# Attention's output projection, norm and router as jobs among the last exponentials, and the first expert's weight row made on TensorE

### What does this kernel compute?

```python
def _gqa(x, qw, qb, kw, kb, vw, vb, ow, ob):
    B, S, D = x.shape
    q = (x @ qw + qb).reshape(B, S, N_HEADS, HEAD_DIM).transpose(0, 2, 1, 3)
...
    scores = jnp.einsum('bhqd,bhkd->bhqk', q, k) / np.sqrt(HEAD_DIM).astype(np.float32)
    attn = jax.nn.softmax(scores, axis=-1)
    out = jnp.einsum('bhqk,bhkd->bhqd', attn, v)
    out = out.transpose(0, 2, 1, 3).reshape(B, S, D)
    return out @ ow + ob

def _moe(x, gate_w, w1, w2):
...
    logits = x_flat @ gate_w
    probs = jax.nn.sigmoid(logits)
    _, sel = jax.lax.top_k(probs, TOP_K)
    w_topk = jnp.take_along_axis(probs, sel, axis=1)
    w_topk = w_topk / (jnp.sum(w_topk, axis=-1, keepdims=True) + 1e-06)
...
    ranks = jnp.take_along_axis(jnp.cumsum(em, axis=0), flat_sel[:, None], axis=1)[:, 0] - 1
    valid = ranks < capacity
...
src = x + _gqa(x, qw, qb, kw, kb, vw, vb, ow, ob)
src = _rmsnorm(src, norm1_w)
src = src + _moe(src, gate_w, w1, w2)
return _rmsnorm(src, norm2_w)
```

### What was edited?

The output projection ("turn_ao", "ow"), the norm with its transposition ("turn_n") and the logits of chunks 0, 1 and 2 become jobs at set steps of units 14 and 15 (table OUT_AT); those of chunk 3 follow the last unit. Work of ScalarE in them (copying the transposed output, applying the norm, scaling by its weight) goes to VectorE. The last two value multiplications of each unit stand behind the first scores of the unit that follows, in its steps 0 and 1; the "values" job goes from step 3, ahead of the max job, to step 2, behind it. The weight row of expert 0 is no longer loaded from DRAM: 16 matmuls with one column of the identity, broadcast, spread it into PSUM, and ScalarE and VectorE copy two chunks each. The four matmuls that start the experts' sums stand ahead of the routing, and the first-layer products of expert 0 behind the row. The gate is loaded at the start of attention.

```diff
             jobs = []
-            if i == 3 and u:
-                jobs.append(("values", u - 1))
             v, m = u + 1 + (i + EARLY) // UM, (i + EARLY) % UM
...
                 jobs.append(("max", v, m))
+            if i == 2 and u:
+                jobs.append(("values", u - 1))
             if i + EARLY == UM + LATE and u + 1 < NU:
                 jobs.append(("rows", u + 1))
+            if (u, i) in OUT_AT:
+                jobs.append(OUT_AT[u, i])
             return jobs
+
+        OUT_AT = {(NU - 2, 20): ("turn_ao", 0), (NU - 2, 22): ("turn_ao", 1), (NU - 2, 24): ("ow", 0), (NU - 2, 26): ("ow", 1),
+                  (NU - 1, 3): ("turn_n", 0), (NU - 1, 5): ("turn_n", 1), (NU - 1, 6): ("turn_ao", 2), (NU - 1, 8): ("logits", 0),
+                  (NU - 1, 10): ("logits", 1), (NU - 1, 12): ("ow", 2), (NU - 1, 20): ("turn_n", 2), (NU - 1, 24): ("logits", 2)}
+        last_jobs = [("values", NU - 1)] + [(what, NC - 1) for what in ("turn_ao", "ow", "turn_n", "logits")]
...
         job_at = {job: n for n, job in enumerate(first_jobs + [j for u in range(NU) for i in range(UM) for j in ahead(u, i)]
-                                                 + [("values", NU - 1)])}
+                                                 + last_jobs)}
...
                           start=True, stop=True).then_inc(s_mjob, 2)
+            elif what == "turn_ao":
+                pe.wait_ge(s_ao, NU - NC + u + 1)
+                for j, t in enumerate(tiles(u)):
+                    m = pe.transpose(PS[:, b, P * j:P * j + P], AO[:, t, :], ident[:, :])
+                m.then_inc(s_mjob, 2)
+            elif what == "ow":
+                pe.wait_ge(s_atc, u + 1)
+                for j, t in enumerate(tiles(u)):
+                    m = pe.matmul(PS[:, b, P * j:P * j + P], AT[:, P * t:P * t + P], gw["ow"][:, :], start=True, stop=True)
+                m.then_inc(s_mjob, 2)
+            elif what == "turn_n":
+                pe.wait_ge(SM["normed"], upto(2, u))
+                pe.sem_inc(SM["normg"], 1)
+                for j, t in enumerate(tiles(u)):
+                    m = pe.transpose(PS[:, b, P * j:P * j + P], XN[:, t, :], ident[:, :])
+                m.then_inc(s_mjob, 2)
+                pe.sem_inc(SM["turned"], 1)
+            elif what == "logits":
+                pe.wait_ge(R0["s_in"], 16)
+                pe.wait_ge(SM["feat"], upto(2, u))
+                for j, t in enumerate(tiles(u)):
+                    m = pe.matmul(PS[:, b, E0 * j:E0 * j + E0], HT[:, P * t:P * t + P], gate0[:, :], start=True, stop=True)
+                m.then_inc(s_mjob, 2)
             else:
...
                 v.wait_ge(s_nmp, u + 1)
+                v.sem_inc(s_mfree, 1)
+            elif what == "turn_ao":
+                if u == 0:
+                    v.wait_ge(SM["tok"], NC)
+                v.tensor_copy(AT[:, cs(u)], PS[:, b, :]).then_inc(s_atc, 1)
+                v.wait_ge(s_atc, u + 1)
+                v.sem_inc(s_mfree, 1)
+            elif what == "ow":
+                a = ts_(u)
+                chain.link(v.tensor_tensor(Y[:, a, :], PS[:, b, :].rearrange("p (t d) -> p t d", t=TPC),
+                                           gw["ob"][:, :].unsqueeze(1).to_broadcast([P, TPC, D]), ALU.add))
+                v.sem_inc(s_mfree, 1)
+                chain.link(v.tensor_tensor(Y[:, a, :], Y[:, a, :], H[:, a, :], ALU.add))
+                v.sem_inc(s_src, 1)
+                norm_stats(v, chain, SM, Y, u, 1e-6, True)
+                if u != 0:
+                    for c in ((0, 1) if u == 1 else (u,)):
+                        v.wait_ge(SM["rstd"], upto(2, c))
+                        v.tensor_tensor(XN[:, ts_(c), :], Y[:, ts_(c), :], rs[:, ts_(c)].unsqueeze(2).to_broadcast([P, TPC, D]),
+                                        ALU.mult).then_inc(SM["normed"], 1)
+            elif what == "turn_n":
+                v.tensor_scalar(HT[:, cs(u)], PS[:, b, :], gw["n1c"][:, 0:1], None, ALU.mult).then_inc(SM["feat"], 1)
+                v.wait_ge(SM["feat"], upto(2, u))
+                v.sem_inc(s_mfree, 1)
+            elif what == "logits":
+                chain.link(v.tensor_copy(logit0[:, ts_(u), :], PS[:, b, 0:TPC * E0].rearrange("p (t e) -> p t e", e=E0)))
                 v.sem_inc(s_mfree, 1)
...
                         pe_values(pe, u, kt - 1, jj)
-                pe_values(pe, u, NT - 1, 0)
-                pe_values(pe, u, NT - 1, 1)
-            pe_job(pe, ("values", NU - 1))
-
-            pe.wait_ge(s_ao, NU)
-            for c in range(NC):
-                if c >= 2:
-                    pe.wait_ge(s_atc, c - 1)
-                for j, t in enumerate(tiles(c)):
-                    last = pe.transpose(PS[:, c % 2, P * j:P * j + P], AO[:, t, :], ident[:, :])
-                last.then_inc(s_at, 1)
-            for c in range(NC):
-                pe.wait_ge(s_atc, c + 1)
-                if c >= 2:
-                    pe.wait_ge(s_src, c - 1)
-                for j, t in enumerate(tiles(c)):
-                    last = pe.matmul(PS[:, 2 + c % 2, P * j:P * j + P], AT[:, P * t:P * t + P], gw["ow"][:, :], start=True, stop=True)
-                last.then_inc(s_ow, 1)
+                    elif u:
+                        pe_values(pe, u - 1, NT - 1, jj)
+            pe_values(pe, NU - 1, NT - 1, 0)
+            pe_values(pe, NU - 1, NT - 1, 1)
+            for job in last_jobs:
+                pe_job(pe, job)
+            pe.sem_inc(R0["s_mm"], 1)
...
             act_values(a, NU - 1)
-            a.wait_ge(SM["tok"], NC)
-            for c in range(NC):
-                a.wait_ge(s_at, c + 1)
-                a.activation(AT[:, cs(c)], PS[:, c % 2, :], ACT.Copy).then_inc(s_atc, 1)
...
                         v_job(v, chain, job)
-            v_job(v, chain, ("values", NU - 1))
-
-            obr = gw["ob"][:, :].unsqueeze(1).to_broadcast([P, TPC, D])
-            v.wait_ge(SM["tok"], NC)
-            for c in range(NC):
-                v.wait_ge(s_ow, c + 1)
-                chain.link(v.tensor_tensor(Y[:, ts_(c), :], PS[:, 2 + c % 2, :].rearrange("p (t d) -> p t d", t=TPC), obr, ALU.add))
-                last = v.tensor_tensor(Y[:, ts_(c), :], Y[:, ts_(c), :], H[:, ts_(c), :], ALU.add)
-                chain.link(last)
-                v.sem_inc(s_src, 1)
+            for job in last_jobs:
+                v_job(v, chain, job)
...
         def sp_moe0(sp, r):
-            sp.dma_start(r["gate"][:, :], A["L0_ffn_gate_w"]).then_inc(r["s_in"], 16)
             for k in range(2):
...
             sp_weights(sp, r)
-            for k in range(2):
-                sp_row(sp, r, k, k)
+            sp_row(sp, r, 1, 1)
             with sp.Fori(0, E0 // 2 - 1) as i:
...
-        def pe_moe0(pe):
-
-
-            pe.wait_ge(R0["s_pd"], 1)
+        def pe_sums0(pe):
+
             for c in range(NC):
...
             pe.sem_inc(s_hfree, 4)
+
+        def pe_row0(pe, r):
+
+            pe.wait_ge(r["s_pd"], 1)
+            for c in range(NC):
+                for j, t in enumerate(tiles(c)):
+                    last = pe.matmul(PS[:, 4 + c, P * j:P * j + P], ident[:, E0 * t:E0 * t + 1].to_broadcast([P, P]), r["wtT"][:, :],
+                                     start=True, stop=True)
+                last.then_inc(r["s_tr"], 1)
+
+        def act_row0(a, r, c):
+            a.wait_ge(r["s_tr"], 1 + c + 1)
+            a.activation(SB[:, 0, ts_(c), :].rearrange("p t n -> p (t n)"), PS[:, 4 + c, :], ACT.Copy).then_inc(s_sb0[0], 4)
+
+        def v_row0(v, r, c):
+            v.wait_ge(r["s_tr"], 1 + c + 1)
+            v.tensor_copy(SB[:, 0, ts_(c), :].rearrange("p t n -> p (t n)"), PS[:, 4 + c, :]).then_inc(s_sb0[0], 4)
+
+        def pe_moe0(pe):
+
+
+            pe.wait_ge(s_sb0[0], 4 * NC)
             with pe.Fori(0, E0 // 2):
...
             act_gqa(a)
-            for c in range(NC):
-                norm_apply(a, SM, Y, 2, c)
-                norm_feat(a, SM, 2, c, gw["n1c"][:, 0:1], zero1[:, 0:1])
             act_route0(a, R0)
+            for c in (0, 2):
+                act_row0(a, R0, c)
             act_moe0(a)
...
             pe_gqa(pe)
-            for c in range(NC):
-                norm_turn(pe, SM, 2, c, (SM["feat"], NC * 2 + c))
-            pe_router(pe, R0, 3 * NC, 16)
+            pe_sums0(pe)
             pe_route0(pe, R0)
+            pe_row0(pe, R0)
             pe_moe0(pe)
...
             v_gqa(v, chain)
-            for c in range(NC):
-                norm_stats(v, chain, SM, Y, c, 1e-6, True)
             v_route0(v, chain, R0)
+            for c in (1, 3):
+                v_row0(v, R0, c)
             v_moe0(v)
...
             for c in range(NC):
```

More of the change, by code:

```diff
@@ L188, in build @@
         gw.update(norms_w)
+        gate0 = sb("gate0", [P, E0])
+        logit0 = sb("logit0", [P, NT, E0])
         TERMS = ((0, 0), (0, 1), (1, 0), (1, 1), (0, 2), (2, 0), (1, 2))
@@ L787, in build @@
         s_pvc, s_ao = sem("s_pvc"), sem("s_ao")
```

(14 more changed lines are left out.)

### What did one profiled run look like?

The page is one execution under the profiler, slowest core; times in us unless marked ns, Lnnn a source line. Parts: engine busy times, 40 slices in busy tenths (PEclk is TensorE's granted clock), DMA queues, the critical chain, the costliest instruction groups (busy, mean ns, idle before and its releaser), DMA issues.

```text
span 2080.8 us, 28060 instructions
## 1 busy us (share of the span) xinstructions
PE 1735.3 (83%) x10350; PEld 791.3 (38%) x10350; DVE 1350.4 (65%) x2649; ACT 1168.6 (56%) x2128; POOL 289.8 (14%) x384
## 2 busy tenths in 40 slices
PE   5898067799999999999848958999888997399998
PEld 3887064122222222222233423444444443244443
DVE  6998876999999899999043354665566655222222
ACT  5565004388888888888833336665566664222222
POOL 3465002200000000000010020111111111111110
PEclk8999577699999999999969978999999999599999
DMA  1000000212000000000104300000000000122420
GB/s 49 1 1 1 0 1 8 58 19 37 2 2 2 2 2 1 2 2 2 32 12 86 91 16 0 16 16 7 10 16 16 16 0 1 49 37 40 60 54 27
DMA packets 76653, 41.19 MB, mean 20 GB/s; under 512 B 22144, under 2 KB 72832, under 8 KB 76528
## 3 DMA queue, kind: packets, MB, share of 16 engines
q1 hardware_dynamic: 75952, 38.75, 9.5%
q10 hardware_dynamic: 576, 0.79, 0.1%
HBM read 36.17 MB, written 3.15 MB: 19 GB/s over the span
## 4 chain that ended last, share of the span: by engine, by line
PE 54%; DVE 30%; ACT 8%; issue 3%; DMA 3%; POOL 1%; SPq 0%; DVEq 0%; ACTq 0%; POOLq 0%
DVE MX L1097 17%; PE PS L1585 6%; PE PS L1153 5%; PE PS L1591 5%; PE PS L2017 4%; PE PS L2018 4%; PE PS L2027 4%; PE PS L1179 3%; ACT tmpb L1223 3%; PE PS L1536 3%; PE PS L523 3%; DMA SB<-scr_w 3%; PE PS L1555 2%; PE PS L1427 2%; PE PS L1420 2%
## 5 line engine op out<-in xcount | busy, mean ns | idle before, releaser
L1223 ACT ACTIVATE tmpb<-PS 128x512 f32<-128x512 f32 x1024 | 553.9, 595 | 100.3 <-PE PS L1179 83.9
L1097 DVE TENSOR_REDUCE MX<-PS 128x2 f32<-128x1024 f32 x512 | 585.9, 1218 | 33.6 <-PE PS L1079 29.7
L1153 PE MATMUL PS<-tmpb,VS 128*32 128x256 f32 x4096 | 327.8, 395 | 14.0 <-ACT tmpb L1223 6.6
L1079 PE MATMUL PS<-KST,QST 56*128 56x512 bf16 x1024 | 206.5, 402 | 22.2 <-DVE MX L1097 21.1
L1179 PE MATMUL PS<-QST,KST 59*128 59x512 bf16 x1024 | 201.8, 391 | 18.0 <-ACT tmpb L1223 15.8
L2052 DVE TENSOR_TENSOR HG<-HG,PS 128x512 f32<-128x512 f32 (+1 forms) x96 | 65.9, 686 | 199.7 <-PE PS L2018 199.7
L2042 ACT ACTIVATE HG<-PS 128x512 f32<-128x512 f32 (+1 forms) x96 | 57.2, 595 | 208.2 <-PE PS L2017 208.2
L1153 PEld LDWEIGHTS PS<-tmpb,VS 128*32 128x32 f32 x4096 | 82.9, 109 | 177.1 <-issue 83.8
L1179 PEld LDWEIGHTS PS<-QST,KST 59*128 59x128 bf16 x1024 | 49.2, 93 | 240.5 <-ACT tmpb L1223 227.5
L1585 PE MATMUL PS<-X,WF 128*128 128x512 f32 x256 | 128.3, 636 | 4.2 <-ACT X L1730 4.2
L1746 ACT ACTIVATE HF<-PS,CL 128x512 f32<-128x512 f32 x128 | 88.0, 687 | 68.6 <-PE PS L1585 68.6
(11 more groups left out here) (313 smaller groups left out, 2553.3 us busy)
## 6 DMA issues: line engine op xcount, KB each, us to landing
SB<-scr_w SPq DMA_DIRECT2D x16, 1024.0 KB, 15.1
WF<-in_L_attn_Wf SPq DMA_DIRECT2D x16, 256.0 KB, 3.0
QST<-NMP SPq DMA_DIRECT2D x192, 1.0 KB
G<-in_L_ffn_w SPq DMA_DIRECT2D x16, 176.0 KB, 2.4
W<-in_L_ffn_w SPq DMA_DIRECT2D x16, 128.0 KB, 2.1
QST<-scr_q SPq DMA_DIRECT2D x14, 128.0 KB
scr_q<-tmpb SPq DMA_DIRECT2D x3, 512.0 KB, 3.6
KST<-scr_k SPq DMA_DIRECT2D x14, 96.0 KB
```

Source lines behind the costliest of these rows:

```text
L1079: pe.matmul(PS[:, b + x, :], QST[r, 2 * g + jj, CH * qc + P * t:CH * qc + P * t + P], KST[r, g, cs(kc)], start=True, stop=True).then_inc(s ...
L1097: r = v.tensor_reduce(MX[:, :, m // (TPC * NC), m // NC % TPC, m % NC], PS[:, b:b + 2, :], AX.X, ALU.max)
L1153: last = pe.matmul(PS[32 * j:32 * j + 32, 3, h], VS[:, kt, u // NC, :], PB[:, kt % 2, j, h], start=(kt == 0 and half == 0), stop=(kt == NT ...
L1223: a.activation(PB[:, kt % 2, j, :], PS[:, at % 3, :], ACT.Exp, scale=HD ** -0.5).then_inc(s_exp, 1)
```

### How fast was the old version?

| | |
|---|---|
| time, median of 3 runs | 2082.84 us (2080.17 to 2083.97) |
| the profiled execution's own time | 2082.48 us |
| its span | 2080.8 us |
| PE busy | 1735.3 us (83%) |
| DVE busy | 1350.4 us (65%) |
| ACT busy | 1168.6 us (56%) |
| max reduction, DVE, 512 times | 585.9 us busy, 33.6 us idle before it |
| exponential, ACT, 1024 times | 553.9 us busy, 100.3 us idle before it |

### Did it help?

Change in run time: -2.5%.

The kernel after takes 2030.26 us (median of 4 runs, 2026.15 to 2033.46) against 2082.01 us for the kernel before (median of 4 runs, 2080.17 to 2083.97): 51.75 us less, a ratio of 0.975 with a 95% interval of 0.973 to 0.977. The forecast was 2044 us with a range of 2025 to 2064.

A forecast was written before the change was run, and what follows sets the result against it. The prediction took a serial chain behind attention, and VectorE as pacing the unit borders, to bound the kernel. Its terms, 23 + 4 + 18 - 6 = 39 us less, gave 2044 us, range 2025 to 2064.

The forecast's parts named there:

- The chain behind attention: Behind attention's last unit only chunk 3's pass stays, 12 us in place of 34.9 for four chunks: 23 us removed.
- The charge for the jobs among the exponentials: Thirteen jobs enter ScalarE's gapless stretch of 52 exponentials, TensorE nearly full: 0.5 us charged per job, 6 us lost.
- The borders: At 15 unit borders, next scores issued first return half of VectorE's 1.26 and 1.63 us idle: 18 us.
- The first expert's row: From transposed weights' copy to row's use, 14.3 us become about 8: 6 us less some 2 for head start, 4.
- The way to a slower kernel: Values job at step 2 makes TensorE wait for ScalarE's copy, 3 us at 15 borders: 2103 us, slower chance 0.04.

### Why was the prediction right in its mechanisms and too small in its sum?

The forecast was 39 us less, in four terms; 51.75 us less were measured, inside the range. The main cause of the outcome is twofold: TensorE no longer holds up the two other engines at the 15 borders of attention's units (28.6 us came back with the borders as before), and three quarters of projection, norm and logits left the chain behind attention (17.4 us net came back with all of it behind the last unit). The first expert's row gave the rest: some 4.8 us between the two traces, and 7.0 us came back with the row by DMA again.

- **The chain behind attention, forecast 23 us: right.** One chunk's pass from first transposition to copied logits was estimated at 12 us and took 13.1; four chunks had taken 34.9. So 21.8 us left, by a chain of dependent steps through TensorE, VectorE and GpSimd, as forecast. The forecast named these steps but gave none of them a time, so that it came so close is in part luck.
- **The charge for the jobs among the exponentials, 0.5 us each and 6 us in all: right.** There are twelve jobs, not the thirteen that the forecast counted. With no jobs there, that stretch was 6.7 us shorter. The exponentials stood 0.33 to 0.83 us at each job, 6.9 us together; TensorE was busy for 596 of the 621 us of attention, so it had little room beside them. Both terms together were forecast at 23 - 6 = 17 us; 17.4 us came back with all of this work behind the last unit.
- **The borders, forecast 18 us: the mechanism was right and the size was the failing step.** The step read "with next scores issued first I expect half back, 1.3 us at each of 15 borders" (which would be 19.5, not 18). It measured 28.6 us, 1.9 us per unit: a unit took 40.2 us before and 38.3 after. Two errors partly cancelled. The border that was read had a wait of 1.63 us for the transpositions, at a granted clock of 0.59, which none of the 13 other borders with max jobs had (0.60 us each), so the idle time per border was about 2.0 us (1.26 for scores, 0.60 for the transpositions, 0.15 behind the division) and not 2.9. And there was no ground for halving: 1.4 us per unit came back with the last value multiplications put ahead of the scores, and with them the wait of 1.26 us for scores; 0.5 us per unit came back with the values job put ahead of the max job, and with it the wait for the transpositions (0.55 us). The change removes both waits. VectorE set the pace there: its idle time per border fell by 1.7 us, from about 2.0 to 0.33, and the unit by 1.9, so idle time of the engine that sets the pace counted in full.
- **The first expert's row, forecast 4 us: near the 4.8 us between the traces, by two errors that cancelled.** The forecast had 8 us from the transposed weights to the first product, in place of 14.3; 10.0 were measured, of which the row's matmuls took 6.68 us at a granted clock of 0.55. So 4.3 us were gained there and not 6. Against that, 2 us were charged for the lost head start of four products; the experts' stretch took 110.7 us with it before and 110.1 without it after, so nothing was lost. With the row by DMA alone 7.0 us came back.
- **The way to a slower kernel** was that the values job at step 2 makes TensorE wait for ScalarE's copy at every unit. TensorE does wait for that copy, but for 0.34 to 0.38 us at the borders with max jobs and not the 3 us feared. VectorE has no wait in front of the division at any of the 14 borders with max jobs, and with the job put back alone to step 3 the kernel took 2035.83 us, 5.6 us more: the place helps.

### What carries over to other kernels?

Where one engine's instructions are issued in a fixed order for all the others, look at every border of a loop for a last consumer that stands ahead of the next producer, and let the old unit's tail trail into the new unit's steps as it does within a unit. Size it by the idle time and the length of several units, not by one border, and count it in full where the waiting engine sets the pace. (A unit's length is the distance between two starts of an instruction that comes once per unit.) Work moved from a serial tail under a full loop is not free: charge each piece by the gap that it opens in the pacing engine, here 0.33 to 0.83 us, and compare that with the tail that it shortens.

### What did the runs show of the hardware?

The views of busy time by stretch of the kernel after show TensorE's granted clock (the figure behind POOL's busy time) near its two levels within 20 us of the chain, 0.50 being 1.2 GHz:

```profile
core 0: us, PE busy (x) PEld busy (x) DVE busy (x) ACT busy (x) POOL busy (x), PEclk, DMA share, GB/s
1028.30:1032.00 3.70, 2.71 (x12) 2.37 (x12) 0.75 (x1) 0.00 (x0) 0.00 (x0) 0.50 0.00 0
...
1034.70:1038.60 3.90, 2.42 (x6) 0.80 (x4) 3.45 (x16) 0.00 (x0) 0.00 (x0) 0.98 0.00 0
1038.60:1042.50 3.90, 0.80 (x4) 0.44 (x4) 2.69 (x10) 0.00 (x0) 0.00 (x0) 0.89 0.00 0
1042.50:1049.20 6.70, 6.68 (x32) 6.49 (x32) 0.69 (x1) 1.70 (x3) 0.00 (x0) 0.55 0.31 71
```

During the four matmuls that start the experts' sums (1032.08 to 1037.13) the clock rose to 0.98. VectorE's choice of experts then left TensorE busy for only 0.80 of 3.9 us, and the row's 32 passes ran at 0.55 though TensorE was busy for 6.68 of 6.70 us. That they would take about half as long at the upper level is an estimate from the fp32 products of 512 columns, whose pairs follow each other by 0.86 us at the upper level and by about 1.7 to 1.9 at the lower. The Trainium skill, page "TensorE: Matmul & The Clock Gate", section "What's actually happening", says that TensorE's clock is throttled by default and released by activity, with two levels of 1.2 and 2.4 GHz; the granted clock of this chain agrees (0.50 and 0.98).

The forecast did not expect either that a head start of four expert products inside the DMA's wait would shorten nothing. In the run with the row by DMA they ran at half pace (6.72 us) and 8.09 us without a matmul followed; in the kernel before they ran at the upper level (3.60 us) and 5.44 us followed. In both the first products behind the wait ran at a lowered pace.
